# Gathering and normalising the first node tiles across a stage boundary of a graph kernel, and moving a weight split into the later stage

**Trace summary.** One profiled execution on the slowest core, in us unless ns is written; L12 is line 12 of the kernel. 1 busy time (PEld: TensorE's weight loads), 2 busy tenths in 40 slices (PEclk: granted clock), 3 DMA queues, 4 the chain that ended last, 5 costly groups with the idle time before them and its releaser, 6 DMA issues. The chain is left out here.

```text
span 1204.4 us, 15603 instructions
## 1 busy us (share of the span) xinstructions
PE 1042.1 (87%) x4756; PEld 797.5 (66%) x4756; DVE 781.1 (65%) x1801; ACT 544.4 (45%) x914; POOL 782.3 (65%) x767
## 2 busy tenths in 40 slices
PE   4699898966499999995899979999799899999884
PEld 2487676746388878871577757777577666766663
DVE  7766666638766677623677845555567666688874
ACT  3455555722244444431344533543344445566652
POOL 5368878733777756737866656565655575588873
PEclk9799999978699999995899989999899999999998
DMA  8522222120343354216654322222434486656682
GB/s 268 179 71 61 69 78 78 44 63 3 78 88 82 79 152 145 87 53 211 190 165 149 114 76 83 86 97 66 130 115 140 165 255 215 221 176 210 221 270 88
DMA packets 91702, 154.28 MB, mean 128 GB/s; under 512 B 36562, under 2 KB 36812, under 8 KB 91370
## 3 DMA queue, kind: packets, MB, share of 16 engines
q0 software_dynamic: 37200, 79.00, 22.3%
q1 hardware_dynamic: 53056, 71.79, 17.9%
q10 hardware_dynamic: 1364, 2.50, 0.7%
HBM read 102.07 MB, written 67.95 MB: 141 GB/s over the span
## 5 line engine op out<-in xcount | busy, mean ns | idle before, releaser
L190 PE MATMUL n_mm<-w_slot_hi,n_hi 128*128 128x512 f32 (+2 forms) x276 | 114.9, 416 | 1.1 <-DVE n_lo L2197 1.1
L1592 POOL DMA_INDIRECT out<-n_s,node_of x39 | 39.9, 1023 | 108.5 <-ACT n_s L1661 69.6
L190 PE MATMUL n_mm<-w_slot_lo,n_hi 128*128 128x512 f32 (+2 forms) x276 | 109.2, 396 | 0.0
L190 PE MATMUL n_mm<-w_slot_hi,n_lo 128*128 128x512 f32 (+2 forms) x276 | 109.1, 395 | 0.0
L330 ACT ACTIVATE waste<-key_row,key_col 125x2500 bf16<-125x2500 f32 x40 | 94.7, 2368 | 5.7 <-PEq L160 5.7
L297 POOL DMA_INDIRECT order<-node_i,place_i x79 | 77.6, 982 | 24.1 <-issue 24.1
L190 PE MATMUL n_mm<-w_dense_hi,n_hi 128*128 128x512 f32 x196 | 90.1, 460 | 2.6 <-DVE n_h L1715 2.6
L190 PE MATMUL n_mm<-w_dense_lo,n_hi 128*128 128x512 f32 x196 | 78.4, 400 | 0.0
L190 PE MATMUL n_mm<-w_dense_hi,n_lo 128*128 128x512 f32 x196 | 78.1, 399 | 0.0
L1586 POOL TENSOR_TENSOR n_xs<-n_xs,half_c 128x512 f32<-128x512 f32 (+1 forms) x59 | 76.2, 1293 | 2.1 <-DMA n_xs<-in_x,node_of 0.8
L1580 POOL DMA_INDIRECT n_xs<-in_x,node_of x59 | 59.4, 1007 | 17.2 <-issue 16.8
(11 more groups left out here) (395 smaller groups left out, 3346.2 us busy)
## 6 DMA issues: line engine op xcount, KB each, us to landing
neigh<-res SPq DMA_DIRECT2D x60, 256.0 KB, 2.9
x_src<-x SPq DMA_DIRECT2D x20, 256.0 KB, 2.0
z_rows<-z SPq DMA_DIRECT2D x20, 256.0 KB, 2.8
z_rows<-res SPq DMA_DIRECT2D x20, 256.0 KB, 2.3
n_xs<-x_src SPq DMA_DIRECT2D x20, 256.0 KB, 3.2
x_mid<-n_x SPq DMA_DIRECT2D x19, 256.0 KB, 2.1
m_mid<-n_h SPq DMA_DIRECT2D x19, 256.0 KB, 2.6
n_xs<-x_mid SPq DMA_DIRECT2D x19, 256.0 KB, 2.9
```

Of the source, the lines that this page charges most:

```text
L190: last = nc.tensor.matmul(bank[0:m, :], a[:, k, 0:m], b[:, k, :], start=(n == 0), stop=(n == 3 * KC - 1))
L1592: self.pool.indirect_dma_start(out, bass.IndirectOffsetOnAxis(ap=node_of[0:m, c:c + 1], axis=0), s2[c % NS][0:m, :], None, bounds_check=se ...
```

**Starting point.**

| | before |
|---|---|
| time, median of 3 runs | 1210.78 us (1210.43 to 1212.61) |
| profiled execution: time, span | 1206.12 us, 1204.4 us |
| PE busy (TensorE matmul) | 1042.1 us, 87% |
| DVE busy (VectorE) | 781.1 us, 65% |
| ACT busy (ScalarE) | 544.4 us, 45% |
| POOL busy (GpSimd) | 782.3 us, 65% |
| mean granted TensorE clock | 0.944 |

**Reference program.**

```python
edge_index = jnp.stack([src, dst])
x = layernorm(x + L0(x, edge_index, edge_attr_8, ...))
x = layernorm(x + L1(x, ..., diag=node_vec, edge_vals=edge_weight, edge_src=src, edge_dst=dst))

# L0: q, k, v = linear(layernorm(x)); softmax over the edges of one origin
att = e / (denom[origin] + 1e-16)
values = segment_sum(att[:, :, None] * v[destination], origin, N)
L0 = x + (values @ W1 + b1) @ W2 + b2

# L1: (h + x) * 0.5 behind two convolutions
def graph_conv(x, W0, W1, b, diag, edge_vals, edge_src, edge_dst):
    self_term = diag[:, None] * (x @ W0)
    msgs = edge_vals[:, None] * (x @ W1)[edge_src]
    neigh = segment_sum(msgs, edge_dst, N)
    return relu(self_term + neigh + b)
```

**Change tried.**

- The eight buffers `xs`, their semaphores and `n_y` are made before the attention part, in room that `conv2_w` had. `conv2_w` moves to where the attention's weights have been given back.
- At the end of the attention part GpSimd issues the gathers of x for node tiles 0 to 7 and adds `half_c` to tiles 0 to 3; steps k leave those out later.
- The step range begins at -3 instead of -7. Steps -3 to -1 ("start") run on each engine ahead of `sums(sum1)`, and steps 0 to 13 are dealt out over its 20 sums. The fetch of a tile's fields comes at k + 2, no longer at k + 7.
- The two halves of W12 are no longer split by GpSimd in the attention. SyncE loads them in `sum1` at t = 3 and 9, ScalarE copies the high part and VectorE subtracts for the low part at t = 6 and 12. TensorE waits for both ahead of `hidden()`.

```diff
...
         TC = T + 1
-        conv2_w = [whole.enter_context(nc.sbuf_tensor(f"w_conv2_{p}", [P, KC, D], F32R)) for p in ("hi", "lo")]
+        NX, EARLY_X, EARLY_ADD = 8, 8, 4
+        xs = [whole.enter_context(nc.sbuf_tensor(f"n_xs{b}", [P, D], F32)) for b in range(NX)]
+        n_x = [nc.alloc_semaphore(f"n_x_buf{b}") for b in range(NX)]
+        n_y = nc.alloc_semaphore("n_y")
+        later_w = whole.enter_context(nc.sbuf_tensor("later_w", [P, 2, D], F32))
         dcol = whole.enter_context(nc.sbuf_tensor("dcol", [TC, ET, 4], F32))
...
-            later_w = sb("later_w", [P, 2, D])
...
                         copy_keys()
-                        later_weights(2, w12g, conv2_w, 0)
-                    if a.c == 11:
-                        later_weights(3, w12g, conv2_w, 2)
                     if a.c == 12:
...
                 tiles(pool, step, ET, UN, before=2)
+                pool.wait_ge(a_order, 32)
+                for c in range(EARLY_X):
+                    alone(pool)
+                    pool.indirect_dma_start(xs[c][:, :], None, x, bass.IndirectOffsetOnAxis(ap=node_of[:, c:c + 1], axis=0),
+                                            bounds_check=bound["N"], oob_is_err=False).then_inc(n_x[c], 16)
+                for c in range(EARLY_ADD):
+                    pool.wait_ge(n_x[c], 16)
+                    nc.gpsimd.tensor_tensor(xs[c][:, :], xs[c][:, :], half_c[:, :], ALU.add).then_inc(n_y, 1)
                 pool.wait_ge(a_look, 16 * ET)
...
         sb, ps = holder(whole)
-        NX, NS = 8, 3
-        xs = [sb(f"n_xs{b}", [P, D]) for b in range(NX)]
+        NS = 3
+        conv2_w = [sb(f"w_conv2_{p}", [P, KC, D], F32R) for p in ("hi", "lo")]
         x1s = [sb(f"n_x1_{b}", [P, D]) for b in range(8)]
...
         mm2 = [ps(f"n_mm2_{b}") for b in range(2)]
-        n_field, n_mid_field, n_x = sems("n_field", 4), sems("n_mid_field", 4), sems("n_x", NX)
+        n_field, n_mid_field = sems("n_field", 4), sems("n_mid_field", 4)
         n_out, n_m_out, n_x1_out = sems("n_out", NS), sems("n_m_out"), sems("n_x1_out", 8)
-        (n_y, n_st1, n_ag1, n_dev1, n_rec1, n_off1, n_x1, n_t1, n_hi1, n_lo1, n_mm1, n_h1, n_t2, n_hi2, n_lo2, n_mm2,
+        (n_st1, n_ag1, n_dev1, n_rec1, n_off1, n_x1, n_t1, n_hi1, n_lo1, n_mm1, n_h1, n_t2, n_hi2, n_lo2, n_mm2,
          n_h2, n_s, n_st2, n_ag2, n_dev2, n_rec2, n_off2, n_res) = (
-            sem(f"n_{n}") for n in ("y", "st1", "ag1", "dev1", "rec1", "off1", "x1", "t1", "hi1", "lo1", "mm1", "h1", "t2", "hi2",
+            sem(f"n_{n}") for n in ("st1", "ag1", "dev1", "rec1", "off1", "x1", "t1", "hi1", "lo1", "mm1", "h1", "t2", "hi2",
                                     "lo2", "mm2", "h2", "s", "st2", "ag2", "dev2", "rec2", "off2", "res"))
         part_sems.clear()
-        FIRST, END = -7, MID + 1
-        STEPS = dict(sum1=(FIRST, 14), bridge1=(14, 16), hidden=(16, 27), bridge2=(27, 29), sum2=(29, 53), bridge3=(53, END))
+        FIRST, END = -3, MID + 1
+        STEPS = dict(start=(FIRST, 0), sum1=(0, 14), bridge1=(14, 16), hidden=(16, 27), bridge2=(27, 29), sum2=(29, 53), bridge3=(53, END))
 
...
             def step(self, k):
-                node(self.fetch_fields, k + 7, FREE)
-                node(self.fetch_x, k + 7)
-                node(self.add, k + 4)
+                node(self.fetch_fields, k + 2, FREE)
+                if k + 7 >= EARLY_X:
+                    node(self.fetch_x, k + 7)
+                if k + 4 >= EARLY_ADD:
+                    node(self.add, k + 4)
                 node(self.send, k - 3, FREE)
...
 
+            W_AT = (6, 12)
+            w_in, w_hi, w_lo = sem("w12_in"), sem("w12_hi"), sem("w12_lo")
             sum1, sum2 = Sums(True), Sums(False)
...
                         b = t % NRES
+                        if s.first and t in (W_AT[0] - 3, W_AT[1] - 3):
+                            i = W_AT.index(t + 3)
+                            if i:
+                                sp.wait_ge(w_lo, i)
+                            sp.dma_start(later_w[:, :, :], weight_rows(w12g)[:, 2 * i:2 * i + 2, :]).then_inc(w_in, 16)
                         sp.wait_ge(s.res, t + 1)
...
 
-                    for t in range(NG - 1):
-                        fetch(t)
+                    if s.first:
+                        for t in range(NG - 1):
+                            fetch(t)
+                        for k in range(*STEPS["start"]):
+                            nodes.step(k)
+                    else:
+                        for t in range(NG - 1):
+                            fetch(t)
                     for t in range(ET):
...
 
+                    if s.first:
+                        for k in range(*STEPS["start"]):
+                            nodes_scalar(act, k)
                     carry(0)
                     for t in range(ET):
                         if t + 1 < ET:
                             carry(t + 1)
+                        if s.first and t in W_AT:
+                            i = W_AT.index(t)
+                            act.wait_ge(w_in, 16 * i + 16)
+                            nc.scalar.activation(conv2_w[0][:, 2 * i:2 * i + 2, :], later_w[:, :, :], ACT.Copy).then_inc(w_hi, 1)
                         for k in share(*s.steps, t, ET):
...
                             nodes_vector(dve, k)
+                        if s.first and t in W_AT:
+                            i = W_AT.index(t)
+                            dve.wait_ge(w_hi, i + 1)
+                            nc.vector.tensor_tensor(conv2_w[1][:, 2 * i:2 * i + 2, :], later_w[:, :, :],
+                                                    conv2_w[0][:, 2 * i:2 * i + 2, :].bitcast(F32), ALU.subtract).then_inc(w_lo, 1)
 
...
                     prepare(t)
+                for k in range(*STEPS["start"]):
+                    nodes_vector(dve, k)
                 sums(sum1)
...
 
+                    pe.wait_ge(w_lo, len(W_AT))
                     for t in range(ET):
...
                     keys(t)
+                for k in range(*STEPS["start"]):
+                    nodes_tensor(pe, k)
                 sums(sum1)
...
```

**After the run.** Run time stayed within half a per cent, up by 0.25%.

The changed kernel takes 1213.17 us (median of 20 runs, 1211.27 to 1216.29), the kernel before beside it 1210.24 us (1206.66 to 1216.17). The ratio is 1.0025, with a 95% interval of 1.0015 to 1.0035: 0.25% slower. The profiled execution of the kernel before (1206.12 us) was 4 us faster than its median and that of the changed kernel (1212.75 us) close to its own, and in the profiled executions of this document the attention ends 1 to 4 us later than in the one of the kernel before, nearly all of it ahead of the attention, where the change has no instruction.

What follows compares the result with a forecast made beforehand. Where the change acts, TensorE was taken to starve first, behind the node pipeline's late head, and then to bound. The gain was 20 - 6.5 - 1 = 12.5 us, giving 1198 us, range 1190 to 1207 us.

Steps and rivals of the forecast that it cites:

- TensorE starves at the head of the stage, since the first node tile is late: Head of node pipeline, 550 to 580 us: TensorE runs only 31 instructions; first tile's add at 568.15, first dense product at 580.23.
- It moves 20 us earlier, and the barrier should hardly move: First dense product near 560 us, 20 us earlier; gathers and adds fill about 16 of GpSimd's 18.11 us gap before the barrier.
- The serial start is estimated at 11 us: After the barrier: match tiles, three norms and two transposes as a serial chain, 11 us from 549, before the first dense product.
- Five sums, at about 1.2 us each, give back 6 to 7 us: Some five sums move from the starved stretch to between dense products, about 1.2 us each at full clock, losing 6 to 7 us.
- The split of W12 costs about 1 us: Split leaves GpSimd in the attention and costs VectorE and ScalarE a few us; 1 us allowed.
- The stages behind shift as a whole: Stages behind the dense stretch: they move earlier as a whole with the 12.5 us gain.
- The rival that the prediction named: Sums stall on VectorE's and GpSimd's in-order queues, serial start delays first sum 7 us; gain eaten, 1214 us; chance 0.06 slower.

**Why the prediction was wrong.**

The prediction was 1198 us, a gain of 12.5 us; measured was 0.25% slower, 1213.17 against 1210.24 us. The main cause: the change runs three priming steps (the first norms and transposes of the node tiles) ahead of the first of the 20 sums and spreads only 14 steps over these sums. 18 of them then stand behind the first dense product in place of 12, and five of the 18 are bare: they have no node step between themselves and the next sum. Each bare sum costs 3.06 us in the dense stretch, 15.3 us in all, and that eats the 12.9 us by which the first dense product came earlier. With the priming steps dealt out among the sums and nothing else changed, two sums there are bare and the kernel took 1205.69 us, 0.37% under the kernel before, in place of 1213.17 us; with none bare it took 1204.77 us.

All times below are counted from the end of TensorE's last attention product. The dense stretch is the way from the first dense product to the sixteenth `n_h`, the result of the sixteenth node tile, which comes behind the last sum.

- "TensorE starves at the head of the stage, since the first node tile is late." Right. The first dense product moved from 39.5 to 26.6 us.
- "It moves 20 us earlier, and the barrier should hardly move." The size was off: 12.9 us came. The adds end 1.8 us behind TensorE's last attention product, and the barrier then ends 4 us later (first key transpose, the first work behind it, at 7.9 in place of 4.0 us). With the four adds put behind the barrier and the gathers left where they are it was 4.0 us again, which rules out the 2 MB of gathers and the late store. The sum compared GpSimd's work with its idle time of 18.11 us. Only 13.3 of these lie ahead of TensorE's last attention product (527.39 to 540.71 us), and the gathers and adds took 15.3 us.
- "The serial start is estimated at 11 us." It took 18.7 us from the first key transpose to the first dense product, two sums among them, where the prediction had 11 us from a point 4 us behind that transpose, and held no sum.
- "Five sums, at about 1.2 us each, give back 6 to 7 us." This is the step that failed. Six sums moved behind the first dense product, from 12 to 18, and the five bare ones cost 2.5 times the price. That price had the matmuls in it and nothing for waits. A bare sum is a link of a chain over three engines: the next sum needs ScalarE's copy of the carried row, the next key transpose needs VectorE's `dst_match`, and both engines do their own share of the last node step first. In the changed kernel's timeline around one such pair:

```profile
598.92 0.27 PE L2310 MATMUL dst_keys<-ident,dkey 126*126 126x126 f32 x1
599.03 1.02 PE L2320 MATMUL dst_sum<-g_pair,dst_match 126*126 126x512 f32 x2
...
599.92 0.40 DVE L2179 TENSOR_SCALAR dst_match<-dst_keys,dcol 126x126 f32<-126x126 f32 x1
...
600.37 0.32 PE L2310 MATMUL dst_keys<-ident,dkey 126*126 126x126 f32 x1 [0.31 <-DVE dst_match L2179]
...
600.75 0.57 ACT L2070 ACTIVATE g_pair<-dst_sum 1x512 f32<-1x512 f32 x1
...
601.57 0.67 PE L2320 MATMUL dst_sum<-g_pair,dst_match 126*126 126x512 f32 x1 [0.88 <-ACT g_pair L2070]
```

  TensorE waits for `dst_match` and then for the carry, where a node step's 24 matmuls covered both before. Over the stretch its waits are 8.2 us in the changed kernel and 1.0 us with one step behind every sum of the stretch. So 7.2 of the 15.3 us are waits, 1.4 us a bare sum. The granted clock takes another part: on the way it is at 0.50 for 10.6 us in the changed kernel (the first 3.8 us and two dips of 3.4 us, from 583.3 and 627.7 us on) and for the first 2.3 us in the other. Work at half the clock takes twice as long, so half of the difference, 4.2 us, is my estimate of what that costs. It leaves about 4 us, 0.8 us a sum, for the matmuls and the key transpose. The Trainium skill, page "Perfetto Trace Analysis", section "Tensor Engine Instruction (MATMUL, LD_WEIGHTS)", says that VectorE, ScalarE and GpSimd take their instructions strictly in order. The trace agrees: VectorE starts this `dst_match` at 599.92 us, behind its part of the step, 0.7 us after the key transpose that it reads has ended.

  Ahead of the first dense product a sum can be nearly free, but only in part. With the steps dealt out, three more sums stand there and that product comes 2.3 us later, 0.8 us a sum, while the priming steps take the time anyway. With two sums more it comes another 5.9 us later, 2.9 us each, which is all that they had saved in the dense stretch.
- "The split of W12 costs about 1 us." Too low, though uncertain in size. Moved alone it made the kernel slower by 0.37% (1213.34 against 1208.65 us, with an interval of 0.25 to 0.50%); its trace shows 3.2 us up to the end, 1.8 of them in the dense stretch. Splitting the halves at the second and fifth sum rather than the seventh and thirteenth changed nothing (1206.44 against 1205.69 us), so its place within the sums is not the reason; where the whole of it goes stays open. It alone is as large as the measured loss, and no run has the early gathers and adds without it, so what these would give by themselves is not shown.
- "The stages behind shift as a whole." Nearly: from the sixteenth `n_h` to the end the kernel took 513.8 us before and 515.1 us after, and 513.7 us with the steps dealt out.
- The rival that the prediction named, a serial start that holds the first sum back and sums that stall on in-order queues, with 1214 us, is what happened, to 1 us. It named GpSimd and VectorE as the queues; the waits shown are on VectorE and ScalarE. It should have had far more than 0.06: the first sum came 13.5 us later (9.2 to 22.7 us), not 7.

In sum, behind the attention's last product: 12.9 us gained at the head, 15.3 us lost to five bare sums and 1.0 us more of way in the dense stretch give 3.4 us slower at the sixteenth `n_h` and 4.7 us at the end of this execution; 2.9 us were measured.

**What to carry to other kernels.**

Work that can hide another chain's waits has to be interleaved with it; put ahead of it, it starts earlier and leaves the chain bare later, so count for each item of the chain what stands between it and the next. Price a link of a cross-engine chain by what it takes in the stretch where it will stand, with its waits and the clock behind them (here 3.06 us for a bare link), not by its matmuls. Before filling an engine's idle time ahead of a barrier, ask which engine closes the barrier, and count only the idle time ahead of the last engine's end: four adds that ended 1.8 us too late opened the barrier 4 us later for everybody. With them behind the barrier and one step to each sum of the dense stretch the kernel took 1202.2 us.

**What the runs showed of the hardware.**

GpSimd's late end held this barrier longer than ScalarE's. GpSimd's last add ended at 544.47 us and the first instruction behind the barrier started at 550.56 us, 6.1 us later:

```profile
539.48 4.99 POOL L1268 TENSOR_TENSOR n_xs<-n_xs,half_c 128x512 f32<-128x512 f32 x4
...
550.56 0.44 PE L2310 MATMUL dst_keys<-ident,dkey 126*126 126x126 f32 x1 [7.92 <-PEq L160]
```

Where GpSimd had been idle for long, in the kernel before, that instruction came 4.0 us behind the end of TensorE's last product, although a copy of 0.60 us on ScalarE and a store of z still stood between them; behind the end of the copy it came 3.3 us later. No instruction fetch and no transfer runs in the last 4 us before the changed kernel's barrier opens. The Trainium skill, page "PSUM — Partial Sum Buffer", section "Engine vs sequencer instructions", says that a drain waits until its engine is fully idle; no run here shows which instruction of GpSimd's end takes the time.
